# Attention over six layers: the map of the mixed inputs one step later, the next projection between the two mixes, norms by log and exp

### What does this kernel compute?

```python
def attn_layer(x, Wqkv, qs, ksc, Wo):            # HEADS 16, DIM_HEAD 64, WINDOW 32
    q, k, v = split(x @ Wqkv)                    # into heads
    q, k = l2norm(q) * qs, l2norm(k) * ksc       # norm over each head's 64 values
    q, k = rotary(q) * scale, rotary(k) / scale
    out = local_attention(q, k, v)               # each window of 32 sees itself and the one before
    return out @ Wo

def ffn_layer(x, g, bln, W1, b1, W2, b2):
    mu = x.mean(-1, keepdims=True)
    var = ((x - mu) ** 2).mean(-1, keepdims=True)
    xn = (x - mu) / jnp.sqrt(var + 1e-05) * g + bln
    a, gate = jnp.split(xn @ W1 + b1, 2, -1)
    return a * gelu(gate) @ W2 + b2

for i in range(6):
    x = attn_layer(shift_tokens(x), ...) + x
    x = ffn_layer(shift_tokens(x), ...) + x
```

### What was edited?

- The map of a tile's mixed inputs (`map_heads`) runs in the step after its mix, in two halves: one between the turns of the first two blocks and the projections 2 and 3, one after the last turns.
- The projections 0 and 1 of the next tile, of the next sequence too, are issued between the two mixes of a step (in the fourth step after the feed-forward matmuls), and their squares are taken on ScalarE then.
- The turned keys and the feed-forward block's transposes go to the `turned` banks instead of `proj`. The key blocks are turned ahead of the query blocks (`TURNS`).
- The inverse square roots are taken as exp(-0.5 ln x) on ScalarE and one Newton round on VectorE, with the four of the layer norm in the same instructions in the fourth step. The maxima of the scores stand between the two.
- The layer norm's scaling and the copy ahead of it run on ScalarE (`f_normed`, `f_staged`) instead of VectorE.

```diff
+
+                        if (new or t < 3) and (prev or t >= 3):
+                            wait(dve, attn_projected, n - 3)
+                            at = PAD + P * ((t - 3) % TILES)
+                            x = at_slot(slice(0, P), s if t >= 3 else before)[:, at:at + P]
+                            dve.tensor_tensor(x, x, mix[:, 0, 0:P], ALU.add).then_inc(attn_added.sem, 1)
...
-                        wait(dve, normed, n - 2)
...
                     if prev and t == 3:
                         wait(dve, f_copied, it - 1)
                         for k in range(TILES):
...
+                        st.then_inc(f_norm_step.sem, 1)
+                        wait(dve, f_norm_step, it - 1, 1)
+                        dve.tensor_scalar(ss[:, 32:], mv[:, :, 1], LN_EPS, None, ALU.add).then_inc(f_norm_step.sem, 1)
+                        wait(dve, f_norm_step, it - 1, 2)
+                    if cur or prev and t == 3:
+                        x, y, h = ss[:, cols], inv[:, i, cols], half[:, cols]
+                        dve.scalar_tensor_tensor(out=x, in0=x, scalar=1e-24, in1=x, op0=ALU.max, op1=ALU.max).then_inc(norm_step.sem, 1)
+                    add_attention()
...
+                    if l1:
+                        for j in range(2):
+                            wait(dve, scored, n - 1, j)
+                            dve.tensor_reduce(half_heads(top, j), s3[j], AX.X, ALU.max).then_inc(top_found.sem, 1)
+                    if cur or prev and t == 3:
+                        wait(dve, rooted, round)
+                        dve.scalar_tensor_tensor(out=h, in0=y, scalar=-0.5, in1=y, op0=ALU.mult, op1=ALU.mult).then_inc(norm_step.sem, 1)
+                        wait(dve, norm_step, round, 1)
+                        dve.tensor_tensor(h, h, x, ALU.mult).then_inc(norm_step.sem, 1)
+                        wait(dve, norm_step, round, 2)
+                        dve.scalar_tensor_tensor(out=y, in0=h, scalar=1.5, in1=y, op0=ALU.add, op1=ALU.mult).then_inc(norm_step.sem, 1)
                     if prev and t == 3:
-                        for k in range(TILES):
-                            st = dve.tensor_scalar(xn[:, k, :], xn[:, k, :], mv[:, k, 0:1], dev[:, k:k + 1], ALU.subtract, ALU.mult)
-                        st.then_inc(f_normed.sem, 1)
+                        wait(dve, norm_step, round, 3)
+                        dve.scalar_tensor_tensor(out=shift[:, :], in0=mv[:, :, 0], scalar=-1.0, in1=inv[:, i, 32:],
+                                                 op0=ALU.mult, op1=ALU.mult).then_inc(f_norm_step.sem, 1)
...
                     if prev and t == 3:
+                        wait(dve, f_scaled, it - 1)
+                        dve.tensor_tensor(xn_lo[:, :], xnT, xn_hi[:, :].bitcast(F32), ALU.subtract).then_inc(f_low.sem, 1)
...
+                    if cur and t == 0 and not ahead:
+                        stage(0, s)
+                        square(0, 0)
+                        square(1, 0)
                     if l1:
                         place_qk(0)
                         place_qk(1)
+                    if cur and t < TILES - 1:
+                        stage(t + 1, s)
+                    elif cur and following is not None:
+                        stage(TILES, following)
+                    if cur:
+                        square(2, t)
+                        square(3, t)
+                    if l1:
                         place_qk(2)
+                        place_qk(3)
+                    if l2:
+                        for j in range(2):
+                            wait(act, p_turned, n - 2, j)
+                            act.activation(probT[:, 4 * j:4 * j + 4, :], turned[j][:, :, :], ACT.Identity).then_inc(p_placed.sem, 1)
+                    if prev and t == 2:
+                        wait(act, attn_added, it * TILES - 1)
+                        wait(act, f_out, it - 2)
+                        for h in range(2):
+                            ch = slice(DH * h, DH * h + DH)
+                            cp = act.activation(xf[ch, :], at_slot(ch, before)[:, PAD - h:PAD - h + L], ACT.Identity)
+                        cp.then_inc(f_staged.sem, 1)
+                    if cur or prev and t == 3:
+                        cols, round = norm_columns(prev, t, cur, n, it)
+                        wait(act, norm_step, round, 0)
+                        act.activation(log[:, cols], ss[:, cols], ACT.Ln).then_inc(logged.sem, 1)
+                        wait(act, logged, round)
+                        wait(act, normed, round - 2)
+                        act.activation(inv[:, i, cols], log[:, cols], ACT.Exp, scale=-0.5).then_inc(rooted.sem, 1)
+                    if l1:
+                        o = (t - 1) % 2
+                        wait(act, qk_placed, n - 1)
+                        act.activation(kT[:, 1 - o, :, :, 0:WIN].rearrange("p c n t -> p (c n) t"),
+                                       kT[:, o, :, :, P:].rearrange("p c n t -> p (c n) t"), ACT.Identity).then_inc(carried.sem, 1)
                     if l2:
                         place(0)
                         place(1)
                     if l1:
-                        place_qk(3)
-                        o = (t - 1) % 2
-                        wait(act, qk_placed, n - 1)
-                        act.activation(kT[:, 1 - o, :, :, 0:WIN].rearrange("p c n t -> p (c n) t"),
-                                       kT[:, o, :, :, P:].rearrange("p c n t -> p (c n) t"), ACT.Identity).then_inc(carried.sem, 1)
+                        for j in range(2):
+                            wait(act, subtracted, n - 1, j)
+                            act.activation(prob[:, 8 * j:8 * j + 8, :], prob[:, 8 * j:8 * j + 8, :], ACT.Exp).then_inc(exped.sem, 1)
+                    if cur and t < TILES - 1:
+                        square(0, t + 1)
+                        square(1, t + 1)
+                    if cur:
+                        wait(act, keys_turned, n)
...
                     if prev and t == 3:
+                        wait(act, f_norm_step, it - 1)
+                        for k in range(TILES):
+                            cp = act.activation(xn[:, k, :], xn[:, k, :], ACT.Identity, scale=inv[:, i, 32 + k:33 + k], bias=shift[:, k:k + 1])
+                        cp.then_inc(f_normed.sem, 1)
                         wait(act, f_back, it - 1)
                         for x in (xn_hi[:, :], xnT):
-                            act.activation(x, proj[1][:, :], ACT.Identity, scale=vec[:, LN_G:LN_G + 1],
+                            act.activation(x, flat(turned[1]), ACT.Identity, scale=vec[:, LN_G:LN_G + 1],
                                            bias=vec[:, LN_B:LN_B + 1]).then_inc(f_scaled.sem, 1)
...
                         for c in range(len(CHUNKS)):
                             open_gate(c)
-                    if first and t == 1:
+                        act.preload_act_table_set("natural_log_exp_and_others")
+                    if t == 3 and following is not None:
+                        square(0, TILES)
+                        square(1, TILES)
...
-                    for j in range(4):
+                    for j in TURNS:
...
-                    def project(j):
-
...
+                        if prev and t == TILES:
+                            wait(pe, (hidden, gated)[j], it - 1, 0)
+                        if j == 0:
+                            wait(pe, low_staged, n)
...
                         pe.matmul(proj[j % 2][:, :], x_lo[:, i, :], w_hi[:, cols], start=False, stop=True).then_inc(qk_projected.sem, 1)
 
-                    def turn_qk(j):
-                        wait(pe, normed, n - 1, j)
-                        if j >= 2:
-                            wait(pe, qk_placed, n - 1, j - 2)
-                        elif l2:
-                            wait(pe, p_placed, n - 2, j)
+                    def turn_qk(p):
+                        j = TURNS[p]
+                        wait(pe, normed, n - 1, p)
+                        if p >= 2:
+                            wait(pe, qk_placed, n - 1, p - 2)
+                        elif p == 0:
+                            wait(pe, keys_placed, n - 1)
+                        elif l3:
+                            wait(pe, p_placed, n - 3)
+                        if p < 2 and prev and t == 0:
+                            wait(pe, (gated, hidden)[p], it - 2, 1)
+                        if p < 2 and first and t == 3:
...
+                    if cur and t == 0 and not ahead:
+                        project(0, 0)
+                        project(1, 0)
+                    if l1:
+                        turn_qk(0)
+                        turn_qk(1)
+                    if l3:
+                        map_heads(0)
                     if cur:
-                        wait(pe, low_staged, n)
-                        project(0)
-                        project(1)
+                        project(2, t)
+                        project(3, t)
+                    if l1:
```

(83 more changed lines are left out.)

134 lines of the change are left out of this document (49 added, 85 removed).

### What did one profiled run look like?

The page is one execution under the profiler, slowest core; times in us unless marked ns, Lnnn a source line. Parts: engine busy times, 40 slices in busy tenths (PEclk is TensorE's granted clock), DMA queues, the critical chain, the costliest instruction groups (busy, mean ns, idle before and its releaser), DMA issues. The chain is left out here.

```text
span 4476.9 us, 99468 instructions
## 1 busy us (share of the span) xinstructions
PE 3652.9 (82%) x32450; PEld 2817.7 (63%) x32642; DVE 3835.1 (86%) x8839; ACT 2839.6 (63%) x5178; POOL 2175.2 (49%) x2780
## 2 busy tenths in 40 slices
PE   5775888888888888888888888888888888888886
PEld 3443666666666666666666666666666666666664
DVE  7996888888888888888888888888888888888886
ACT  4553666666666666666666666666666666666664
POOL 2332645545545545545554455554545455455452
PEclk8997999999999999999999999999999999999998
DMA  1001000000000000000000000000000000000000
GB/s 47 0 0 35 21 0 0 0 0 4 24 0 0 0 0 4 24 0 0 0 0 4 24 0 0 0 0 4 23 0 0 0 0 4 3 0 0 0 0 19
DMA packets 29050, 26.73 MB, mean 6 GB/s; under 512 B 8596, under 2 KB 26306, under 8 KB 27618
## 3 DMA queue, kind: packets, MB, share of 16 engines
q1 hardware_dynamic: 28898, 24.85, 2.2%
HBM read 22.75 MB, written 2.10 MB: 6 GB/s over the span
## 5 line engine op out<-in xcount | busy, mean ns | idle before, releaser
L1116 POOL TENSOR_TENSOR b_qk<-b_qk,b_other 128x512 f32<-128x512 f32 x768 | 967.3, 1281 | 866.4 <-DVE b_other L881 866.4
L1123 POOL TENSOR_TENSOR b_qk<-b_qk,b_inv 128x512 f32<-128x512 f32 x768 | 776.6, 1043 | 604.3 <-DVE b_inv L126 604.3
L1008 ACT ACTIVATE b_sq<-b_proj 128x512 f32<-128x512 f32 x768 | 457.4, 596 | 651.9 <-PE b_proj L1160 615.0
L1210 PE MATMUL b_mix<-b_y,b_wvo 128*128 128x128 f32 x6144 | 764.2, 283 | 77.8 <-ACT b_y L1026 77.8
L1210 PEld LDWEIGHTS b_mix<-b_y,b_wvo 128*128 128x128 f32 x6144 | 722.9, 196 | 129.2 <-ACT b_y L1026 123.1
L879 DVE TENSOR_TENSOR b_qk<-b_proj,b_table 128x512 f32<-128x512 f32 x768 | 525.4, 684 | 121.2 <-ACT b_sq L1008 119.3
L1019 ACT ACTIVATE b_kT<-b_turned 64x512 f32<-64x512 f32 x768 | 453.0, 590 | 258.3 <-PE b_turned L1169 253.8
L1158 PE MATMUL b_proj<-b_w_hi,b_x_hi 128*128 128x512 f32 x768 | 367.6, 479 | 252.1 <-DVE b_other L881 180.6
L881 DVE TENSOR_TENSOR b_other<-b_proj,b_table 128x512 f32<-128x512 f32 x768 | 523.3, 681 | 0.0
L884 DVE TENSOR_REDUCE b_ss<-b_sq 128x8 f32<-128x512 f32 x768 | 487.6, 677 | 0.0
L1199 PE MATMUL b_scores<-b_kT,b_qT 128*32 128x128 f32 x12288 | 415.1, 276 | 49.4 <-issue 49.4
(11 more groups left out here) (222 smaller groups left out, 6808.8 us busy)
## 6 DMA issues: line engine op xcount, KB each, us to landing
b_wqk<-in_Wqkv_dram SPq DMA_DIRECT2D x6, 1024.0 KB, 5.6
b_wvT<-in_WvT_dram SPq DMA_DIRECT2D x6, 512.0 KB, 7.8
b_wo<-in_Wo_dram SPq DMA_DIRECT2D x6, 512.0 KB, 9.6
a_xin<-in_xT_dram SPq DMA_DIRECT2D x1, 2048.0 KB, 7.8
a_xtok<-in_x_dram SPq DMA_DIRECT2D x8, 256.0 KB, 6.7
out_dram<-c_tok SPq DMA_DIRECT2D x8, 256.0 KB, 2.3
b_wqk<-in_W_dram SPq DMA_DIRECT2D x6, 341.0 KB, 3.0
b_qk_scale<-in_qk_scale_dram SPq DMA_DIRECT2D x6, 128.0 KB, 5.6
```

The source lines that it names most:

```text
L1008: act.activation(sq[:, j, :], proj[j % 2][:, :], ACT.Square).then_inc(squared.sem, 1)
L1116: pool.tensor_tensor(qk[:, i, j, :], qk[:, i, j, :], other[:, j, :], ALU.add).then_inc(rope_summed.sem, 1)
L1123: pool.tensor_tensor(x, x, inv[:, i, 8 * j:8 * j + 8].unsqueeze(2).to_broadcast([P, 8, DH]), ALU.mult).then_inc(normed.sem, 1)
L1210: mm = pe.matmul(mix[:, 0, 0:P], wvo[:, 2 * c + h, :], y[:, c, h, :], start=(h == 0 and c == 0), stop=(h == 1 and c == PAIRS - 1))
```

### How fast was the old version?

| | |
|---|---|
| device time, median of 3 runs | 4476.52 us (4470.5 to 4485.54) |
| time of the profiled execution | 4478.67 us |
| its span in the profile | 4476.9 us |
| TensorE matmul busy | 3652.9 us (82%) |
| VectorE busy | 3835.1 us (86%) |
| ScalarE busy | 2839.6 us (63%) |
| GpSimd busy | 2175.2 us (49%) |

### What happened to the run time?

The kernel now needs 4.3% less time.

The changed kernel takes 4283.14 us (median of 4 runs, 4277.7 to 4291.8) against 4481.03 us (4 runs, 4470.5 to 4487.52): a ratio of 0.9565, 95% interval 0.9549 to 0.9581. That is 198 us less, where 407 us less were forecast, and outside the range of 3950 to 4230 us.

What follows compares the result with a forecast made beforehand. VectorE's in-order list, busy 864.77 of 1000 us, was taken to set the step. Terms of 62 + 50 + 32 = 144 us, counted as about 100, took 400 us from 4477: 4070 us predicted, 8 in 10 between 3950 and 4230.

Steps and rivals of the forecast that it cites:

- sum of 144 us: Attention stage: VectorE work and waits removed, 62 + 50 + 32 = 144 us of 1000, to 856 us.
- counted on 100: Two thirds to three quarters of the 144 us expected, about 100 us of 1000, as nearly full engines wait for each other.
- 50 us for the layer norm's scaling: Layer norm's scaling moves from VectorE to ScalarE, which has room: 50.0 us of 1000 off VectorE.
- 62 us for two Newton rounds: Two of three Newton rounds leave VectorE, two thirds of 3 x (27.4 + 3.7): 62 us of 1000.
- 32 us for the squares: Early projections and squares remove most of the 31.9 us of 1000 that VectorE waits for squares between steps.
- The 40.5 us of waiting for scores left standing: VectorE's wait for scores, 40.5 us of 1000, stays: the map's second half and turned probabilities now come ahead of scores.
- TensorE's 842.25 us of 1000: TensorE's busy time in the attention stage, taken as the next bound, close to VectorE's forecast 856 us.
- The way to a slower kernel: Score loop becomes the longest chain, norms standing behind maxima on VectorE; 1 us more a step gives about 4670 us; slower 0.05.

### Why was the prediction wrong in its size?

**The main cause.** The change shortens the three ordinary steps of a sequence from 17.7 us on average to 16.0 us and leaves the fourth, with the feed-forward block, at 29.5 us (28.7 before). The forecast took VectorE's load for the time of the step in all four. Its sum of 144 us in 48 steps is 1.96 us for an ordinary step and 6.1 us for a fourth one, with the layer norm's scaling; measured were 1.7 us and -0.8 us. In the fourth step VectorE's load does not set the time: VectorE was busy 24.7 of 29.3 us there before the change and 19.6 of 29.7 us after, and the 5.1 us in between became waiting (in the whole program 215 of the 409 us of work that VectorE lost).

The block passes link by link through scaling (ScalarE), turn (TensorE), gain and bias (ScalarE), feed-forward matmuls (TensorE), gate (ScalarE), product (VectorE) and output (TensorE). Counted from the start of one such step, before and after the change, the scaled tokens were ready at 16.4 and 16.3 us, the feed-forward matmuls began at 19.1 and 18.4 us, the output matmuls at 23.7 and 26.1 us, and VectorE added the block's result to x at 26.5 and 29.0 us. So the time that left VectorE did not shorten this path, and the middle of it grew longer. A reordering of ScalarE's list alone, with the four scalings ahead of the exponentials and nothing taken away, brought the changed kernel from 4283.1 to 4194.7 us.

**The step that failed: "the sum is 62 + 50 + 32 = 144 us of 1000".** It added up instructions that left VectorE, without asking in which step they stood and what waited behind them. The prediction allowed for a quarter to a third of it being lost to waits and counted on 100; about 45 of 1000 came. Term by term:

- *50 us for the layer norm's scaling.* It was 4.17 us of VectorE in each fourth step, 200 us in the program. Put back on VectorE in the changed kernel, it cost 53 us (4335.7 us), as most of it filled time in which VectorE waited. The size was off by a factor of four.
- *62 us for two Newton rounds.* The instructions went, but what they are worth depends on the step. With the old norms in the new order, and the addition to x ahead of them, the kernel took 4516.4 us. Its ordinary steps were 16.1 to 16.4 us, hardly longer than the 16.0 us of the changed kernel, because two things cancelled: the long norms filled 1.3 us in which VectorE waited for scores and took some more, and the weighing of the probabilities fell back from 1114 to 736 ns. Its fourth step was 33.4 to 34.3 us, as there the norms held back the exponentials and with them the scalings. With the new norms in the old order the kernel took 4615.4 us, 137 us more than the kernel before, though VectorE had less to do, because ScalarE waited for the sums of squares ahead of a copy that the scores need. Neither half of the change is a gain as I built it: the order with the old norms costs 38 us, the norms in the old order 137 us, and together they give 198 us. The order brings ordinary steps of about 16.3 us where the kernel before had 17.7, and the short norms take the fourth step back from about 33.8 to 29.5 us. The terms do not add.
- *32 us for the squares.* The size came out (the wait fell from 31.9 to 3.4 us of 1000), but in part by luck. VectorE does go from the weighing of one step to the rotary products of the next without a gap, as forecast. Where the weighing was short again, with the exponentials kept in PSUM, VectorE waited 28.4 us of 1000 for squares, now those of the step's third projection; with the old norms, where it was short too, 23.8 us. The longer weighing had covered this wait.
- *The 40.5 us of waiting for scores left standing.* Right: 49.2 us after.
- *What the sum left out.* The integer guess (8.6 + 8.6 us of 1000), the layer norm's own inverse roots (21.6 us) and the copy ahead of it (10.1 us) left VectorE too, and the weighing took 44 us more (65.9 us before, 109.5 us after). These nearly cancel, so that VectorE's load fell by 409 us in the program, near the 448 us that the first two terms make in 192 steps; that agreement is luck.

**The collision that the sum did not hold.** The norms now end behind the maxima in VectorE's order, so GpSimd's 4 us of multiplications begin 2.9 us ahead of the weighing of the probabilities (2428.44 and 2431.38 us in one step); before the change they began 6.5 us ahead of it (2468.59 and 2475.10 us) and were over in time. The weighing rose from 713 to 1114 ns and GpSimd's multiplication from 1043 to 1138 ns. Two kernels show the collision from both sides. With the exponentials kept in PSUM, so that the weighing reads one large operand less from SBUF, they took 686 and 1044 ns, the ordinary step 15.1 to 15.2 us, and the kernel 4200.1 us. With the old norms, which end ahead of the maxima, they took 736 and 1043 ns, although the weighing still read both operands from SBUF. So 83 us of the 213 us by which the time missed the forecast (4283 less 4070) go with this collision: the ordinary steps gained 0.8 us each without it, and the fourth ones lost 0.7 us. VectorE in the changed kernel and the following rotary product:

```profile
2431.38 2.14 DVE L955 TENSOR_TENSOR b_prob<-b_prob,b_total 128x512 f32<-128x512 f32 x2
...
2433.45 0.68 DVE L887 TENSOR_TENSOR b_qk<-b_proj,b_table 128x512 f32<-128x512 f32 x1
```

The pair takes 2.14 us, and the next step begins the moment it ends, so all of it is on the chain. The Trainium skill, "SBUF — State Buffer", section "Who interferes with whom", says that a VectorE instruction with two SBUF inputs contends with a GpSimd instruction that reads SBUF, and that the port pair the two share is an exclusive lock. The traces agree: with both inputs in SBUF and GpSimd running beside it, each engine's instruction was longer than with one input in PSUM, and in the pair shown above GpSimd's last multiplication took 1.53 us instead of 1.04 us beside VectorE's first weighing of 0.69 us, and VectorE's second weighing then took 1.53 us.

**TensorE's clock.** The forecast had TensorE's 842.25 us of 1000, at a granted clock of 0.99, as the next bound. The windows of the fourth step show what more waiting does to it. The changed kernel, and then the kernel before (busy times of PE, PEld, DVE, ACT, POOL, then the granted clock):

```profile
2538.00:2542.00 4.00, 1.00 (x7) 0.54 (x6) 3.83 (x7) 3.95 (x9) 4.00 (x6) 0.99 0.00 0
2542.00:2548.50 6.50, 5.24 (x14) 3.98 (x15) 1.18 (x2) 2.99 (x4) 1.35 (x4) 0.50 0.00 0
2548.50:2555.70 7.20, 7.20 (x32) 5.00 (x31) 2.91 (x4) 4.79 (x7) 0.00 (x0) 0.98 0.00 0
```

```profile
2574.40:2578.70 4.30, 2.25 (x21) 2.06 (x19) 4.26 (x6) 0.00 (x0) 4.04 (x4) 0.99 0.00 0
2578.70:2582.00 3.30, 3.24 (x14) 3.15 (x15) 2.93 (x6) 2.09 (x4) 0.00 (x0) 0.50 0.00 0
```

The idle time ahead of the turn of the scaled tokens, and the start of the output matmuls, after and before:

```profile
2542.31 1.12 PE L1333 MATMUL b_turned<-ident,b_hid 128*128 128x128 f32 x4 [3.32 <-ACT b_hid L1098]
...
2552.05 2.74 PE L1344 MATMUL b_mix<-b_hid,b_w 128*128 128x512 f32 x6
```

```profile
2578.76 1.11 PE L1296 MATMUL b_proj<-ident,b_hid 128*128 128x128 f32 x4 [2.10 <-DVE b_hid L927]
...
2585.88 2.74 PE L1306 MATMUL b_mix<-b_hid,b_w 128*128 128x512 f32 x6
```

After an idle time of 3.3 us the clock stands at half (1.2 GHz of 2.4) for 6.5 us; before the change, where part of the map stood between, it stood there for 3.3 us after an idle time of 2.1 us. Ten of the feed-forward matmuls now start 0.43 us apart instead of 0.23 us, and the 18 of them up to the gate take 6.3 us from the first start to the start of what follows, against 4.65 us before the change: 1.6 us of a fourth step. Behind them stand the early projections (1.4 us), and these two make the later start of the output matmuls. This was not tested by itself, and what the kernel would gain without it is open. The early scalings changed the clock as well (6.3 to 5.8 us for the same matmuls; granted clock 0.954 over that kernel, 0.942 over the changed one), so a part of their gain is due to it.

**The way to a slower kernel** that the prediction named, the score loop (normed queries, turns, map, scores, maxima, norms) growing longer because the norms stand behind the maxima, did not show: ordinary steps are 16.0 us, shorter than any before the change.

**What stays open.** Which part of the new order shortens the ordinary steps, the map's move or the early projections, was not taken apart; the trace shows only that the waits for squares at the start of a step and the 3.8 us of map between the scores and the next projections are gone. The early projections ahead of the output matmuls were not tried behind them. The two improvements that the runs found, the early scalings and the exponentials in PSUM, were not tried together. With the exponentials in PSUM TensorE is busy 14.5 us of an ordinary step of 15.2 us, so little is left there for work taken off VectorE.

### What carries over to other kernels?

Work taken off the busiest engine is worth nothing until it is known which steps it stands in and who waits behind it: find the steps of different kind, read for each how long the busy engine waits, and sum by kind and not over a stretch that mixes them. In a pipeline of in-order engines the place of an instruction weighs more than its length: the four scalings gave 88 us by standing earlier, and a logarithm of 0.23 us set ahead of the wrong copy was part of a loss of 137 us. When work is shifted in time on one engine, look at what it now runs beside.

### What did the runs show of the hardware that was not expected?

- Two elementwise instructions of 128x512, one on VectorE with both inputs in SBUF and one on GpSimd, lengthen each other when they run at the same time: 1114 ns and 1138 ns on average, against 686 ns and 1044 ns when VectorE's larger input lies in PSUM, and 736 ns and 1043 ns when GpSimd's work is over in time. A single weighing reached 1566 ns, and GpSimd's instruction on a 128x1 tile right behind took 637 ns (median) instead of 194 ns.
- The logarithm and the exponential of a 128x32 tile took 0.23 us each on ScalarE, and they brought no table loads beyond the two for each feed-forward block (12 and 12 in the stretch of 1000 us, 1283 ns each; the kernel before had 13, 12 and 1). The Trainium skill, "ScalarE: Activation LUTs", section "Table sets: the hidden batching unit", says that one set holds both functions; the trace agrees.
